# One-hot chunks of two tables from one instruction, lookups over four PSUM banks

## The edit

The tables' chunks no longer come one table after another. Work goes in ten phases: in phase 0 the first half of table 0, in phases 1 to 7 the second half of one table together with the first half of the next, in phase 8 the second half of table 7, in phase 9 the two tables of ten chunks together. Where two tables share a phase, one VectorE instruction of 2 x 512 elements writes the one-hots of one chunk of each into two neighbouring slots; a supertile has 38 such instructions and 8 single ones, where it had 84. The number of slots stays four. The ids of the tables lie in one tensor, so that two of them can be read by one access pattern. The tables take turns in four banks (the two of the lookups and the two of the products), the first half lookup uses bank 2, and the clearing of the two product banks at the start goes. A constant of the schedule that paces the gathers (`FIRST_CHUNK`) goes from 1.3 to 1.15.

```diff
+NPAIR = NH - 2
+PHASES = NPAIR + 2
+HK = CHUNKS[0] // 2
+NBANK = 4
-FIRST_CHUNK, HALF_STEPS, ... = 1.3, 5, 23, 12, 2, 3
+FIRST_CHUNK, HALF_STEPS, ... = 1.15, 5, 23, 12, 2, 3
+def phase_tables(p):
+    if p in (0, NPAIR):
+        return [min(p, NPAIR - 1)]
+    return sorted([p - 1, p] if p < NPAIR else [NPAIR, NPAIR + 1], key=lambda h: h % NI)
+def phase_chunks(p):
+    if p > NPAIR:
+        return range(CHUNKS[NPAIR])
+    return range(HK * (p % 2), HK * (p % 2) + HK)
+def chunks_before(p):
+    return sum(len(phase_tables(q)) * len(phase_chunks(q)) for q in range(p))
-        hot_ids = [sb(f"hot_ids{i}", [P, ST * P], i32) for i in range(NI)]
+        hot_ids = sb("hot_ids", [P, NI, ST * P], i32)
...
     # SyncE, before the ids of table h are loaded
-                    wait(onehot_ready, NCH * n + FROM[h - NI + 1])
+                    wait(onehot_ready, NCH * n + chunks_before(last_phase(h - NI) + 1))
...
     # VectorE
-                for h in range(NH):
-                    if first:
-                        split_low(h)
-                    dve.wait_ge(hot_ids_ready[h % NI], 16 * (ids_uses(n, h) + 1))
-                    for c in chunks(h):
-                        if first and h == 0 and c == part_of(0, 1)[0]:
-                            split_low(0, 1)
+                for p in range(PHASES):
+                    tables = phase_tables(p)
+                    for h in tables:
+                        if first_phase(h) == p:
+                            if first and p == 1:
+                                split_low(0, 1)
+                            if first:
+                                split_low(h)
+                            dve.wait_ge(hot_ids_ready[h % NI], 16 * (ids_uses(n, h) + 1))
+                    a, d = tables[0] % NI, tables[-1] % NI - tables[0] % NI
+                    for k in phase_chunks(p):
+                        c = chunks_before(p) + len(tables) * (k - phase_chunks(p)[0])
                         if not (first and c < NO):
-                            dve.wait_ge(onehot_used, NCH * n + c - NO + 1)
-                        k = c - FROM[h]
-                        row = row_number[0:CR, KINDS.index(CHUNKS[h]), k:k + 1]
-                        dve.tensor_scalar(onehot[:, c % NO, :], hot_ids[h % NI][0:CR, :], row, None,
-                                          ALU.is_equal).then_inc(onehot_ready, 1)
+                            dve.wait_ge(onehot_used, NCH * n + c + len(tables) - NO)
+                        row = row_number[0:CR, KINDS.index(CHUNKS[tables[0]]), k:k + 1]
+                        dve.tensor_scalar(onehot[:, c % NO:c % NO + len(tables), :],
+                                          hot_ids[0:CR, a:a + d + 1:d or 1, :], row, None, ALU.is_equal)\
+                           .then_inc(onehot_ready, len(tables))
...
-            for i in range(2):
-                dve.memset(ps_dot[i][:, :], 0.0).then_inc(cleared, 1)
...
     # TensorE
-                for h in range(NH):
-                    if first:
-                        pe.wait_ge(lo_ready, splits(h, 0))
-                    pe.wait_ge(hot_read[h % 2], hot_uses(n, h))
-                    if h < 2 and not first:
-                        pe.wait_ge(dot_read[h], bank_reads(n, 0, h) - 1)
-                    for c in chunks(h):
-                        ...
-                        pe.wait_ge(onehot_ready, NCH * n + c + 1)
-                        pe.matmul(ps_hot[h % 2][:, :], table_hi[:, c, :], onehot[:, c % NO, :], ...)
-                        pe.matmul(ps_hot[h % 2][:, :], table_lo[:, c, :], onehot[:, c % NO, :], ...)\
-                          .then_inc(onehot_used, 1)
+                for p in range(PHASES):
+                    tables = phase_tables(p)
+                    for h in tables:
+                        if first_phase(h) == p:
+                            if first:
+                                pe.wait_ge(lo_ready, splits(h, 0 if h == 0 else 1))
+                            pe.wait_ge(hot_read[h % NBANK], hot_uses(n, h))
+                            if h < NBANK and not first:
+                                pe.wait_ge(dot_read[h % 2], bank_reads(n, 0, h) - 1)
+                    for k in phase_chunks(p):
+                        c = chunks_before(p) + len(tables) * (k - phase_chunks(p)[0])
+                        pe.wait_ge(onehot_ready, NCH * n + c + len(tables))
+                        for at, h in enumerate(tables):
+                            bank, of = banks[h % NBANK], onehot[:, (c + at) % NO, :]
+                            ...
+                            pe.matmul(bank[:, :], table_hi[:, FROM[h] + k, :], of, start=begin, stop=False)
+                            pe.matmul(bank[:, :], table_lo[:, FROM[h] + k, :], of, start=False, stop=end)\
+                              .then_inc(onehot_used, 1)
```

More of the change, by code:

```diff
@@ L87, with first_phase, last_phase, chunks_through @@
 STORED = 16 * (4 + 2)
-FIRST_CHUNK, HALF_STEPS, TILE_STEPS, FIRST_TILE, BANK_STEPS, GATHER_STEPS = 1.3, 5, 23, 12, 2, 3
+FIRST_CHUNK, HALF_STEPS, TILE_STEPS, FIRST_TILE, BANK_STEPS, GATHER_STEPS = 1.15, 5, 23, 12, 2, 3
 FIRST_LOOKUP, FIRST_GATHER, LANDING, LEAD = 15, 9, 5, 24
+assert CHUNKS[:NPAIR] == [2 * HK] * NPAIR and CHUNKS[NPAIR] == CHUNKS[NPAIR + 1] and HK % NO == 0 and NI == NO == 4
 assert ST == 4 and LAG1 < LAG2 < ST and NCH % NO == 0 and NH % 2 == 0 and NX == 10 and NGX == BACK + 1 == NG - 1
+def phase_tables(p):
[8 more added lines that the diff above has]
+    return sum(len(phase_tables(q)) * len(phase_chunks(q)) for q in range(p))
+def first_phase(h):
+    return h if h < NPAIR else NPAIR + 1
+def last_phase(h):
+    return h + 1 if h < NPAIR else NPAIR + 1
+def chunks_through(h):
+    p = last_phase(h)
+    tables = phase_tables(p)
+    return chunks_before(p + 1) - (len(tables) - 1 - tables.index(h))
 def within_reach():
@@ L216, in dlrm_tower @@
         half_read = sem("half_read")
-        hot_read = [sem(f"hot_read{i}") for i in range(2)]
+        hot_read = [sem(f"hot_read{i}") for i in range(NBANK)]
         rows_ready = [[sem(f"rows_ready{t}_{part}") for part in range(2)] for t in range(ST)]
@@ L292, in hot_uses, with hot_uses_through, half_bank @@
         def hot_uses(n, h):
-            return (NH // 2) * n + h // 2
+            return len(range(h % NBANK, NH, NBANK)) * n + h // NBANK
+        def hot_uses_through(n, k):
+            return len(range(k, NH, NBANK)) * (n + 1)
+        def half_bank(c):
+            return banks[2] if c == 0 else banks[0]
         def ids_uses(n, h):
@@ L361, in load_hot_ids @@
                 ids = x["hot_ids"][h:h + 1, bass.ds(n * (ST * P), ST * P)].rearrange("a s -> (a s)")
-                sp.dma_start(hot_ids[h % NI][:, :], ids.partition_broadcast(P))\
+                sp.dma_start(hot_ids[:, h % NI, :], ids.partition_broadcast(P))\
                   .then_inc(hot_ids_ready[h % NI], 16)
@@ L570, in half_out @@
                 at = column0(2 * c) + NC - 1
-                act.copy(eT[:, :, :, at, :], ps_hot[0][:, 0:2 * P].rearrange("d (i q b) -> d i q b", i=2, b=2))\
+                act.copy(eT[:, :, :, at, :], half_bank(c)[:, 0:2 * P].rearrange("d (i q b) -> d i q b", i=2, b=2))\
                    .then_inc(half_read, 1)
@@ L617, in supertile @@
                 for h in range(NH):
-                    act.wait_ge(onehot_used, NCH * n + FROM[h + 1])
+                    act.wait_ge(onehot_used, NCH * n + chunks_through(h))
                     act.copy(eT[:, :, :, NC + h:NC + h + NH + 1:NH, :],
-                             ps_hot[h % 2][:, :].rearrange("d (a i q b) -> d i q a b", a=2, i=2, b=2))\
-                       .then_inc(hot_read[h % 2], 1)
+                             banks[h % NBANK][:, :].rearrange("d (a i q b) -> d i q a b", a=2, i=2, b=2))\
+                       .then_inc(hot_read[h % NBANK], 1)
                     if first and h + NB < NH:
@@ L690, in lookups @@
             def lookups(n, first):
-                for h in range(NH):
-                    if first:
-                        pe.wait_ge(lo_ready, splits(h, 0))
-                    pe.wait_ge(hot_read[h % 2], hot_uses(n, h))
-                    if h < 2 and not first:
-                        pe.wait_ge(dot_read[h], bank_reads(n, 0, h) - 1)
-                    for c in chunks(h):
-                        if first and h == 0 and c == part_of(0, 1)[0]:
-                            pe.wait_ge(lo_ready, splits(0, 1))
-                        pe.wait_ge(onehot_ready, NCH * n + c + 1)
[L701 to L704, removed]
+                for p in range(PHASES):
+                    tables = phase_tables(p)
+                    for h in tables:
[10 more added lines that the diff above has]
+                            bank, of = banks[h % NBANK], onehot[:, (c + at) % NO, :]
+                            begin = p == first_phase(h) and k == phase_chunks(p)[0]
+                            end = p == last_phase(h) and k == phase_chunks(p)[-1]
```

(15 more changed lines are left out.)

## What the kernel has to compute

```python
e = jnp.stack([tbl_0[ids[:, 0]], ..., tbl_26[ids[:, 26]]], axis=1)   # (2048, 27, 128)
dot = jnp.einsum('bnd,bmd->bnm', e, e)
z = dot.reshape(2048, 27 * 27)[:, idx]          # idx: the 351 pairs i < j
h = jnp.concatenate([z, dense_ctx], axis=1)     # dense_ctx: (2048, 16)
h = jnp.maximum(h @ W_top1 + b_top1, 0.0)       # (367, 512)
h = jnp.maximum(h @ W_top2 + b_top2, 0.0)       # (512, 256)
y = h @ W_top3                                  # (256, 1)
```

## The kernel as it stood

| what | value |
|---|---|
| time, median of three runs | 381.75 us (381.62 to 384.31) |
| the profiled execution, its own time | 382.08 us |
| the profiled execution, its span | 380.2 us |
| TensorE matmul busy | 346.0 us, 91% |
| TensorE weight load busy | 301.2 us, 79% |
| GpSimd busy | 272.9 us, 72% |
| VectorE busy | 215.8 us, 57% |
| ScalarE busy | 98.1 us, 26% |
| mean granted TensorE clock | 0.991 |

### One profiled run, no edit

The page is one execution under the profiler, slowest core; times in us unless marked ns, Lnnn a source line. Parts: engine busy times, 40 slices in busy tenths (PEclk is TensorE's granted clock), DMA queues, the critical chain, the costliest instruction groups (busy, mean ns, idle before and its releaser), DMA issues.

```text
span 380.2 us, 9230 instructions
## 1 busy us (share of the span) xinstructions
PE 346.0 (91%) x3768; PEld 301.2 (79%) x3768; DVE 215.8 (57%) x462; ACT 98.1 (26%) x190; POOL 272.9 (72%) x272
## 2 busy tenths in 40 slices
PE   2989888884999999999999999999799999988996
PEld 2666667774887889999987889988677889987885
DVE  3899995620299995252289992322189993322200
ACT  2433512221212212323212112332212112333222
POOL 5887887777777777777787777777777777777300
PEclk9999999997899999999999999999999999999999
DMA  7999716555448411255457511455547611443420
GB/s 199 274 247 239 189 35 177 126 137 131 122 89 171 134 48 57 65 132 137 108 120 167 138 50 55 85 129 125 135 93 151 156 48 53 86 100 93 95 41 21
DMA packets 71139, 45.24 MB, mean 119 GB/s; under 512 B 53101, under 2 KB 59629, under 8 KB 71097
## 3 DMA queue, kind: packets, MB, share of 16 engines
q1 hardware_dynamic: 60578, 25.80, 30.7%
q0 software_dynamic: 8448, 17.32, 17.0%
q10 hardware_dynamic: 2070, 1.53, 1.6%
HBM read 38.75 MB, written 5.87 MB: 117 GB/s over the span
## 4 chain that ended last, share of the span: by engine, by line
PE 60%; POOL 12%; DVE 9%; issue 9%; DMA 7%; ACT 1%; ACTq 1%; POOLq 0%; SPq 0%
PE ps_hot L701 16%; PE ps_hot L703 16%; POOL rows L471 12%; DVE onehot L515 8%; PE ps_hot L747 6%; PE ps_h L760 5%; PE ps_tr L729 5%; PE ps_h L782 4%; PE ps_dot L747 4%; DMA rows<-in_tbl,cold_ids 3%; DMA dots<-in_tbl 2%; DVE table_lo L481 1%; PE ps_hot L718 1%; DMA dots_scratch<-dots 1%; PE ps_h L803 1%
## 5 line engine op out<-in xcount | busy, mean ns | idle before, releaser
L471 POOL DMA_INDIRECT rows<-in_tbl,cold_ids x264 | 272.0, 1030 | 82.4 <-issue 70.4
L515 DVE TENSOR_SCALAR onehot<-hot_ids,row_number 125x512 fp32r<-125x512 int32 x336 | 146.7, 490 | 3.4 <-DMA hot_ids<-in_hot_ids 2.1
L701 PE MATMUL ps_hot<-onehot,table_hi 125*128 125x512 f32 x336 | 134.5, 400 | 13.2 <-DVE onehot L515 13.2
L703 PE MATMUL ps_hot<-onehot,table_lo 125*128 125x512 f32 x336 | 132.9, 396 | 0.0
L701 PEld LDWEIGHTS ps_hot<-onehot,table_hi 125*128 125x128 f32 x336 | 64.3, 191 | 32.0 <-issue 9.4
L703 PEld LDWEIGHTS ps_hot<-onehot,table_lo 125*128 125x128 f32 x336 | 64.4, 192 | 12.9
L531 DVE COPY eT<-ps_tr 128x512 f32<-128x512 f32 (+1 forms) x36 | 23.3, 648 | 72.7 <-PE ps_tr L729 69.7
L619 ACT COPY eT<-ps_hot 128x512 f32<-128x512 f32 x40 | 26.9, 672 | 105.9 <-PE ps_hot L703 105.9
L729 PE MATMUL ps_tr<-ident,rows 128*128 128x128 f32 x264 | 42.3, 283 | 11.3 <-DMA rows<-in_tbl,cold_ids 10.6
L760 PE MATMUL ps_h<-zT,w 128*128 128x128 f32 x360 | 50.5, 280 | 1.8 <-issue 1.8
L760 PEld LDWEIGHTS ps_h<-zT,w 128*128 128x128 f32 x360 | 45.9, 196 | 2.3 <-issue 2.2
(11 more groups left out here) (39 smaller groups left out, 136.0 us busy)
## 6 DMA issues: line engine op xcount, KB each, us to landing
hot_ids<-in_hot_ids SPq DMA_DIRECT2D x40, 256.0 KB, 5.4
dots_scratch<-dots SPq DMA_DIRECT2D x62, 87.8 KB
rows<-in_tbl,cold_ids POOLq DMA_INDIRECT x264, 3.4
zT<-dots_scratch SPq DMA_DIRECT2D x47, 58.5 KB
w<-in_tbl SPq DMA_DIRECT2D x3, 448.0 KB
dots<-in_tbl SPq DMA_DIRECT2D x2, 560.0 KB
dots<-in_tbl SPq DMA_DIRECT2D x2, 448.0 KB
w<-in_tbl SPq DMA_DIRECT2D x1, 560.0 KB
```

Of the source, the lines that this page charges most:

```text
L471: pool.indirect_dma_start(out=rows[k % NR][:, f, :], out_offset=None, in_=x["cold"][f][:, :], in_offset=bass.IndirectOffsetOnAxis(ap=cold_ ...
L515: dve.tensor_scalar(onehot[:, c % NO, :], hot_ids[h % NI][0:CR, :], row, None, ALU.is_equal).then_inc(onehot_ready, 1)
L701: pe.matmul(ps_hot[h % 2][:, :], table_hi[:, c, :], onehot[:, c % NO, :], start=(c == FROM[h]), stop=False)
L703: pe.matmul(ps_hot[h % 2][:, :], table_lo[:, c, :], onehot[:, c % NO, :], start=False, stop=(c == FROM[h + 1] - 1)).then_inc(onehot_used, 1)
```

## Timing with the edit

The kernel now needs 5.6% more time.

The changed kernel took 401.83 us (median of 10 runs, 400.17 to 407.54) against 380.52 us before (10 runs beside it): 1.056 times as long, 95% interval 1.051 to 1.061. That is slower, as forecast, but by 21 us where 8 were forecast.

A forecast was written before the change was run, and what follows sets the result against it. The prediction took GpSimd's gathers and, in later supertiles' lookups, TensorE to bound the kernel, with VectorE binding only in the first supertile. It summed 381.75 + 13 - 3 - 2 to about 390 us, range 375 to 402.

The forecast's parts named there:

- 13 us of stalls: Lookups of three later supertiles: TensorE stalls 0.11 us a pair over 114 pairs, making 13 us.
- a faster first supertile: First supertile, where VectorE binds: fewer one-hot instructions save 3 us on the path.
- waits for gathers would absorb: Existing waits for gathers would absorb about 2 us of the stalls in later supertiles.
- The round of a pair of slots: Later lookups: reading, rewriting and handing back takes 2.05 us for two pairs, 1.03 a pair, where TensorE needs 0.91.
- the four matmuls: TensorE's reading of one pair of slots: 0.228 us each with the last lasting 0.389, making 1.07 us.
- the handover to VectorE: In the round of slots, VectorE starts 0.04 us after the pair's matmuls end.
- the one-hot: In the round of slots, a wide one-hot of 1024 elements takes 0.76 us on VectorE.
- the handover back: In the round of slots, TensorE starts 0.18 us after a one-hot is done.
- Its 5 us of VectorE: First supertile: fewer one-hot starts save some 5 us of VectorE, of which 3 count on the path.
- That longer VectorE instructions hold GpSimd's gathers back: GpSimd's gathers: longer VectorE instructions may hold them back more; nothing was added for it.
- The way to the faster side: Wide one-hot of 0.5 us or less: round fits in 1.82 us, 375 us; faster by over 1% had chance 0.25.

## Afterwards

### Why the prediction had the sign right and the size too small

The main cause is the one the prediction named: with one-hots made two at a time, four slots are only two pairs, and reading a pair, rewriting it and handing it back takes longer than TensorE needs for the other pair. Making each chunk by its own instruction again, with everything else of the change kept, took 381.97 us, the time of before. Late rows are no part of it: with 26 of the 264 gathers left out in each, the kernel before took 375.03 us, the changed kernel 401.35, and the changed kernel with six slots, so three pairs, 379.17. There the third pair alone takes back 22 of the 26 us. The time, 401.83 us, lay just inside the forecast range of 375 to 402 us.

The forecast added 13 us of stalls, took off 3 us for a faster first supertile and 2 us that waits for gathers would absorb. Measured between the two profiled spans, it was 21.4 us of stalls, 3.8 us lost in the first supertile and 4.8 us absorbed: 20.4 us. So one term was too small, and one had the wrong sign.

- **The round of a pair of slots (read, rewritten, read again), forecast as 2.05 us, was 2.21 us on average: this is the term that was mis-sized.** The forecast stall was 0.11 us a pair, 13 us in all. Measured, the four pairs of a phase take 4.41 us (VectorE's starts at 207.20 and 211.61 us), 1.10 us a pair, so 0.19 us above 0.91; 114 pairs make 22 us, and the lookups of the three later supertiles grew by 7.3, 7.0 and 7.1 us, 21.4 in all. The terms in order: the four matmuls, forecast as 1.07 us, took 1.15 to 1.19, since where TensorE had to wait the second matmul starts 0.31 to 0.33 us after the first and not 0.23; the handover to VectorE took 0.12 to 0.14 instead of 0.04; the one-hot took 0.75 as forecast (0.76); the handover back took 0.06 within a phase, less than the 0.18 forecast, but about 0.25 in the round that opens the next phase. That makes 2.08 and 2.33 us by turns. What makes the opening of a phase slower was not tested; there TensorE also waits for its new bank.
- **The first supertile, forecast to win 3 us, lost 3.8: this step failed.** The prediction counted VectorE's saved starts and left out that the splits of the tables stand in the same round. (Its 5 us of VectorE don't come out of its terms, either: a wide one-hot of 0.76 us in place of two starts of 0.80 saves 1.5 us in 38.) From the start of a split to the next one-hot VectorE needs 1.13 us, and with two pairs TensorE has at most one in hand. The one-hots of a table's worth of chunks came every 4.35 us before (23.14 to 27.49 us) and every 4.88 us after (29.48 to 34.36 us). With six slots, three pairs, they came every 4.01 us (23.32 to 27.33 us): the saving is there once the slots suffice. The lookups of the first supertile ended 9.4 us later (55.8 to 65.2 us). Of these, 3.6 us belong to the new order, as with single instructions in that order they ended at 59.4 us: in both, the splits of the last two tables stand together ahead of the last phase, and TensorE waits there, 2.32 us in the changed kernel and 2.14 us with single instructions. Behind that wait the changed kernel's matmuls start 0.43 us apart for some 3 us instead of 0.23, with a granted clock of 0.83 from 50 to 60 us (a mean of the two levels, 2.4 and 1.2 GHz). Part of the 9.4 us is hidden, because before TensorE's transposes waited 5.8 us for gathers behind these lookups.
- **What is absorbed in the later supertiles, forecast as 2 us, was about 5 us.** The later lookups lost 21.4 us, the later supertiles 7.5 + 4.7 + 4.4 = 16.6. Before, TensorE waited 4.7 us for rows in the third and fourth; after, the rows were there when it came, and such waits have gone from the list.
- **That longer VectorE instructions hold GpSimd's gathers back was put at nothing; it cost nothing here, but it was the next limit.** GpSimd's gathers are off the changed kernel's chain (2%), and leaving 26 out changed nothing. But with six slots, where TensorE's pairs start every 0.91 us again, the kernel took 400.53 us, and with the same gathers left out 379.17 us. No run shows a reason why both limits come to about 400 us. A gather takes longer beside wide one-hots (1.28 us on average in the lookups of a supertile with six slots, 1.03 before), and GpSimd has nothing to spare: it stood almost end to end even before.
- **The way to the faster side** asked for a wide one-hot of at most 0.5 us. It took 0.75, so that way was closed. With the round mended by two more slots, wide one-hots of 0.75 us still took 400.53 us, through the gathers; how faster ones would have fared was not run.

### What to carry to other kernels

Count a ring in units of what is handed over at once: merging two instructions halves the depth, and the sum of reading, handover, rewriting and handover back, with the reader's slower start after a wait, must stay below the depth times the reader's pace. Here 2.21 us stood against two pairs of 0.91 us. Saving starts on an engine that already runs ahead of its reader wins nothing, so look first at who waits for whom. When two engines stand close to the same limit, lift one limit alone and then both: here two more slots alone left the time at 400.53 us, and only with fewer gathers as well (379.17 us) did the time show that the slots had been mended.

### What the runs showed of the hardware that was not expected

Gathers can fall into step with VectorE's instructions. With one-hots every 0.452 us on average a gather started every 1.36 us, three of them, in a stretch of the kernel before (139.64 to 141.00 us); with pairs every 0.907 us it started every 1.81 us, two of them, in a stretch with six slots; with VectorE quiet every 1.25 us. In the run with six slots the gather begun at 217.72 us met a one-hot that ran from 217.45 to 218.20 us, and ended at 219.23 us, 1.03 us after it, where a gather alone takes 0.94 us: it looks as if it stood still until the one-hot was over.

```profile
217.45 0.75 DVE L569 TENSOR_SCALAR onehot<-hot_ids,row_number 125x1024 fp32r<-125x1024 int32 x1 [0.15 <-PE ps_hot L760]
...
217.72 1.51 POOL L521 DMA_INDIRECT rows<-in_tbl,cold_ids  x1 [0.30 <-issue]
...
218.35 0.75 DVE L569 TENSOR_SCALAR onehot<-hot_ids,row_number 125x1024 fp32r<-125x1024 int32 x1 [0.15 <-PE ps_dot L760]
```

So a longer instruction held a gather back by more, though VectorE was busy for less of the time in sum (193.5 us with six slots, 215.8 before).

The Trainium skill, "SBUF — State Buffer", section "Who interferes with whom", says that VectorE in its two-port mode and GpSimd lock each other out for a whole instruction and don't share the bandwidth. The trace agrees for the gather, by its 1.03 us after the one-hot. It shows no such lock the other way: the next one-hot, from 218.35 to 219.10 us, took its usual 0.75 us while that gather was still on. That these one-hots run in such a mode is not shown directly.
